# A four-layer graph network: layer 1's second pass one unit deeper, one of its one-hots moved to VectorE, and layer 3's compares read from PSUM

## The edit

In layer 1's second pass, everything from the product with node rows on runs one unit later. VectorE makes the fifth one-hot of a unit when it takes the unit, and GpSimd the first four; the end of the pipeline is written by a helper. In layer 3, the counts that the compares read lie in PSUM, and the one-hots are turned into a bf16 PSUM tile that ScalarE copies with one instruction.

```diff
+def drain(*parts):
+    for k in range(1, max(lag for _, lag in parts) + 1):
+        for of, lag in parts:
+            if lag >= k:
+                of(ITERS1 - 1, V - 1 + k - lag)
...
-        counts0, counts2 = PS[7][:, 0:P], PS[4][:, 0:P]
+        counts0, counts2, counts3 = PS[7][:, 0:P], PS[4][:, 0:P], PS[7][:, 0:P]
+        turned3_ps = PS[6][:, 0:H * P // 2].bitcast(BF16)
... GpSimd, one_hots1
-                    for q in range(H):
+                    for q in range(H - 1):
... TensorE, messages1
-                    for of, lag in ((turn_hot, 1), (add_own, 1), (sum_up1, 3)):
+                    for of, lag in ((turn_hot, 1), (add_own, 2), (sum_up1, 4)):
... TensorE, turn3
-                    last = nc.tensor.matmul(PS[6 + q // 4][:, q % 4 * P:q % 4 * P + P], onehotb[:, u % 2 * H + q, :],
-                                            identb[:, :], start=True, stop=True)
+                    last = nc.tensor.transpose(turned3_ps[:, q * P:q * P + P], onehotb[:, u % 2 * H + q, :], identb[:, :])
... ScalarE, messages1
-                    for of, lag in ((turned_hot, 1), (soft_tail, 2)):
+                    for of, lag in ((turned_hot, 1), (soft_tail, 3)):
... ScalarE, turned3
-                last = nc.scalar.activation(to[:, 0:512], PS[6][:, :], ACT.Copy)
-                if MINE3[u] > 4:
-                    last = nc.scalar.activation(to[:, 512:640], PS[7][:, 0:P], ACT.Copy)
-                last.then_inc(s_turned3, 1)
+                n_turned = MINE3[u] * P
+                nc.scalar.activation(to[:, 0:n_turned], turned3_ps[:, 0:n_turned], ACT.Copy).then_inc(s_turned3, 1)
... VectorE, take_payload
-                v.tensor_tensor(key[:, u * H:u * H + H], ring1[u][:, :, D + 2], s_shift[:, at], ALU.subtract)
-                v.tensor_scalar(payS[:, at, :], ring1[u][:, :, D + 1:D + 3], 1.0, None, ALU.mult
+                done(v.tensor_tensor(key[:, u * H:u * H + H], ring1[u][:, :, D + 2], s_shift[:, at], ALU.subtract))
+                v.tensor_scalar(payS[:, at, :], ring1[u][:, :, D + 1:D + 3], 1.0, None, ALU.mult)
+                done.wait()
+                v.tensor_scalar(hot1[u][:, H - 1, :], iota[:, 0:P], key[:, u * H + H - 1:u * H + H], None, ALU.is_equal
                                 ).then_inc(s_took, 1)
... VectorE, messages1
-                    for of, lag in ((take_payload, 0), (add_pre, 2), (soft, 3), (add_up1, 4)):
+                    for of, lag in ((take_payload, 0), (add_pre, 3), (soft, 4), (add_up1, 5)):
... VectorE, layer 3
+            v.tensor_copy(counts3, iota[:, 0:P])
-                v.tensor_tensor(to, iota[:, 0:P].unsqueeze(1).to_broadcast([P, w, P]),
+                v.tensor_tensor(to, counts3.unsqueeze(1).to_broadcast([P, w, P]),
-                step(v.tensor_tensor(hi_oh[:, 0:w, :], iota[:, 0:NB].unsqueeze(1).to_broadcast([P, w, NB]),
+                step(v.tensor_tensor(hi_oh[:, 0:w, :], counts3[:, 0:NB].unsqueeze(1).to_broadcast([P, w, NB]),
```

More of the change, by code:

```diff
@@ L911, in _ @@
             repeat(pe, ITERS1, messages1)
[L912 to L915, removed]
+            drain((turn_hot, 1), (add_own, 2), (sum_up1, 4))
             def update(i):
@@ L1192, in _ @@
             repeat(act, ITERS1, messages1, done, peel=2)
-            soft_tail(ITERS1 - 1, V - 2)
-            turned_hot(ITERS1 - 1, V - 1)
-            soft_tail(ITERS1 - 1, V - 1)
+            drain((turned_hot, 1), (soft_tail, 3))
             def update(i):
@@ L1683, in _ @@
             repeat(dve, ITERS1, messages1, done, peel=2)
[L1684 to L1693, removed]
+            drain((add_pre, 3), (soft, 4), (add_up1, 5))
             dve.wait_ge(s_acc1, UNITS)
```

## What the kernel has to compute

```python
# layer 1: an edge network, summed by source node
edge_features = concatenate([h[src], h[dst], edge_attr], axis=-1)
messages = softplus(edge_features @ W1 + b1) @ W2 + b2
aggregated = segment_sum(messages, src, num_segments=6250)

# layer 3: attention with 4 heads, a softmax over the edges of each dst
hh = (h @ weight).reshape(6250, 4, 32)
alpha = leaky(einsum(hh[src], a_i) + einsum(hh[dst], a_j))
e = exp(alpha - segment_max(alpha, dst)[dst])
alpha = e / (segment_sum(e, dst)[dst] + 1e-16)
out = segment_sum(hh[dst] * alpha[:, :, None], dst)
```

## Where the time went without the edit

| | |
|---|---|
| median of 3 executions | 5299.18 us (5298.54 to 5305.39) |
| profiled execution, its span | 5310.49 us, 5308.7 us |
| busy share of the span | POOL 66%, DVE 57%, PE 54%, ACT 26% |
| layer 1, 2520 to 3180 us: ScalarE's first copy of a unit (L1175) | 163 times in 660 us, so 4.05 us a unit |
| there: a GpSimd one-hot (L590, `onehot<-iota,key`) | 698 ns, five a unit |
| there: DMA engines' mean busy share on the loads' queue | 37.0% |
| one-hots of 128x640 with the counts in PSUM (L1471, elsewhere) | 817 ns |
| layer 3: GpSimd's gathers (L643) x306 | 297.4 us busy, 86.5 us idle before them |

### Its profile

The page is one execution under the profiler, slowest core; times in us unless marked ns, Lnnn a source line. Parts: engine busy times, 40 slices in busy tenths (PEclk is TensorE's granted clock), DMA queues, the critical chain, the costliest instruction groups (busy, mean ns, idle before and its releaser), DMA issues.

```text
span 5308.7 us, 88912 instructions
## 1 busy us (share of the span) xinstructions
PE 2870.2 (54%) x17803; PEld 2421.0 (46%) x17804; DVE 3029.5 (57%) x8954; ACT 1403.6 (26%) x3758; POOL 3516.4 (66%) x4307
## 2 busy tenths in 40 slices
PE   5655545450566666665777775215555555435540
PEld 1444434340366666665666775214444444324430
DVE  6755555558422222223677776526666666649995
ACT  1000000001222222221677774313333333331110
POOL 1777777770177777777888880037777777557763
PEclk7776666665888888888999997555555555568785
DMA  2122222220033333333333330052222222210001
GB/s 62 44 51 52 52 52 52 52 52 6 24 101 99 100 99 99 99 100 88 87 84 85 84 85 4 12 71 52 52 52 52 52 52 52 35 29 3 3 3 37
DMA packets 368367, 301.46 MB, mean 57 GB/s; under 512 B 89220, under 2 KB 326484, under 8 KB 367814
## 3 DMA queue, kind: packets, MB, share of 16 engines
q0 software_dynamic: 92960, 164.77, 12.5%
q1 hardware_dynamic: 271268, 134.99, 10.9%
q10 hardware_dynamic: 4098, 1.25, 0.1%
HBM read 234.29 MB, written 69.71 MB: 57 GB/s over the span
## 4 chain that ended last, share of the span: by engine, by line
POOL 35%; issue 26%; PE 16%; DVE 9%; DMA 7%; ACT 3%; SPq 2%; POOLq 2%; DVEq 1%; ACTq 0%
POOL mrow L540 11%; POOL rows L540 10%; DMA messages<-mrow,pidx 6%; POOL messages L576 5%; POOL edge L643 5%; PE PS L889 4%; PE PS L901 3%; PE PS L876 2%; POOL idxs L516 1%; PE PS L804 1%; POOL mrow L651 1%; ACT turned L1176 1%; DMA score<-small 1%; PE PS L680 1%; PE PS L700 1%
## 5 line engine op out<-in xcount | busy, mean ns | idle before, releaser
L576 POOL DMA_INDIRECT messages<-mrow,pidx x830 | 816.4, 984 | 331.3 <-issue 247.2
L540 POOL DMA_INDIRECT rows<-table,idxs x840 | 804.5, 958 | 308.5 <-issue 203.1
L540 POOL DMA_INDIRECT mrow<-table,idxs x830 | 795.5, 958 | 229.3 <-issue 202.5
L822 PE MATMUL PS<-ident,onehot 128*128 128x128 f32 x830 | 237.8, 319 | 375.1 <-DVE onehot L1471 364.9
L1604 DVE TENSOR_SCALAR mrow<-pay 128x10 f32 (+1 forms) x166 | 27.3, 164 | 713.6 <-DMA messages<-mrow,pidx 713.6
L1463 DVE TENSOR_TENSOR ACC<-ACC,PS 128x129 f32 x830 | 239.7, 289 | 333.3 <-PE PS L730 231.3
L1471 DVE TENSOR_TENSOR onehot<-PS,dst_rel 128x640 f32<-128x640 f32 x474 | 387.1, 817 | 15.2 <-PE PS L865 3.1
L643 POOL DMA_INDIRECT edge<-table,idxs x306 | 297.4, 972 | 86.5 <-issue 77.6
L889 PE MATMUL PS<-Hn,turned 128*128 x1680 | 233.5, 287 | 163.6 <-ACT turned L1176 163.6
L822 PEld LDWEIGHTS PS<-ident,onehot 128*128 128x128 f32 x830 | 132.2, 159 | 404.9 <-DVE onehot L1471 205.3
L730 PE MATMUL PS<-rows,onehot 128*128 128x129 f32 x840 | 171.9, 375 | 234.9 <-DMA rows<-table,idxs 143.8
(11 more groups left out here) (462 smaller groups left out, 8756.9 us busy)
## 6 DMA issues: line engine op xcount, KB each, us to landing
edge<-in_edge_attr_dram SPq DMA_DIRECT2D x830, 64.0 KB
rows<-messages SPq DMA_DIRECT2D x280, 66.0 KB
mrow<-messages SPq DMA_DIRECT2D x280, 66.0 KB, 1.9
pay<-messages SPq DMA_DIRECT2D x280, 66.0 KB, 1.9
rows<-table,idxs POOLq DMA_INDIRECT x840, 2.5
mrow<-table,idxs POOLq DMA_INDIRECT x830
messages<-mrow,pidx POOLq DMA_INDIRECT x830
edge<-table,idxs POOLq DMA_INDIRECT x306, 2.4
```

Source lines behind the costliest of these rows:

```text
L540: nc.gpsimd.indirect_dma_start(rings[h // 2][:, j % R, 0:width], None, table[:, :], bass.IndirectOffsetOnAxis(idxs[:, j:j + 1], 0)).then_i ...
L576: nc.gpsimd.indirect_dma_start(messages[:, :], bass.IndirectOffsetOnAxis(pidx[:, j:j + 1], 0), mrow[:, j, :], None, bounds_check=E - 1, oo ...
L822: nc.tensor.transpose(turn_ps(q)[:, 0:P], onehot[:, h * H + q, :], ident[:, :])
```

## On the chip

The kernel now needs 0.57% more time.

The changed kernel takes 5329.51 us, median of 5 (5326.85 to 5340.3), beside 5301.27 us of the kernel before, median of 5. The ratio is 1.0057, interval 1.0046 to 1.0068: 28 us slower. The two halves of the change go opposite ways. From the first to the last of the 168 copies of turned one-hots, layer 1's second pass took 671.4 us before (2529.1 to 3200.5) and 713.6 us after (2530.2 to 3243.8), 4.02 and 4.27 us a unit: 42 us lost. From the first to the last of the 306 gathers, layer 3 took 401.5 us before (4751.9 to 5153.4) and 385.2 us after (4798.3 to 5183.5): 16 us won.

What follows compares the result with a forecast made beforehand. The prediction took layer 1's six-slot load loop as the bound: its terms summed to 8.0 us over two units, 4.0 a unit, leaving about 8 us of gain, with layer 3 likeliest 0: 5291 us, range 5225 to 5345.

Steps and rivals of the forecast that it cites:

- the old waits: Layer 1's second pass: TensorE's 0.94 us a unit for ScalarE's copy and VectorE's 0.99 for products, both taken out.
- The loop through the six slots: Layer 1's second pass: each slot held a unit longer, so reloading it takes back nearly the whole possible 126 us gain.
- that loop, put at 8.0 us: Layer 1's second pass: take, one-hot, add and softplus, sum, hand-overs, issues, landing over two units; 4.0 us a unit.
- the sum: Layer 1's loop: TensorE sums unit n-4 after VectorE's softplus step, about 1.4 us, before the load for n+2 starts.
- the 1.62 put down for add and softplus: Layer 1's loop: VectorE's add and softplus step together, from 2808.75 to 2810.37.
- the 2.4: Layer 1's loop: five load issues for a unit, about 2.4 us, ahead of a landing of 1.9 us.
- about 8 us won: Layer 1's second pass: what is left of the gain once the loop holds a unit at 4.0 us.
- the old unit: Layer 1's second pass before the change: 4.05 us a unit on average, with no engine filling it.
- the extra one-hot: Layer 1's second pass: one more one-hot made by VectorE, 0.2 us, while GpSimd makes four instead of five.
- layer 3: Compares about as long from PSUM as SBUF (817, 822 ns); GpSimd's index copies may shorten: 0 to 8 us, likeliest 0.
- The rival in the prediction: Layer 1's last load lands late: loop 8.6 us, 4.3 a unit, kernel 5341 us; slower by over 0.2% given 0.32.

## Afterwards

### Why the prediction was wrong

**The main cause.** Six load slots were too few for a pass one unit deeper. Each slot is held a unit longer, so taking unit n+2 waits, through the load, for work that starts with taking unit n. That loop took 8.46 us for two units, 4.23 us a unit, where a unit had taken 4.02; layer 1's pass grew from 671.4 to 713.6 us. With a unit's five loads issued as one of the same bytes (some of its rows those of a neighbouring tile), this deeper kernel fell from 5329.51 to 5254.0 us. The shallow one, with layer 1's pass as before and only layer 3 changed, stayed where it was: 5294.61 us, beside 5288.67 with five loads. About half of the loss came in with the one-hot that was moved to VectorE, which lies in this loop: with all five one-hots on GpSimd again the deeper kernel took 5310.08 us. No run gave the ring more slots.

**Right in part: the old waits go.** The prediction said that TensorE's wait for ScalarE's copy and VectorE's wait for the products would both vanish. VectorE's 139 us of waits for products (2560 to 3180 us) did vanish, and TensorE's for the copy fell from 149 to 28 us. But TensorE now waited 144 us for VectorE's add, for which the prediction had no term.

**Right: the loop through the six slots takes the gain back.** It was named as take, add, softplus step, sum, load, over two units, and the waits for loads appeared as said: from 1 to 144 us in the same stretch.

**Wrong: the length of that loop, put at 8.0 us.** This is the step that failed. The prediction let the sum start when VectorE's softplus step ends. In TensorE's program the product of a later unit stands ahead of that sum, and the product waits for VectorE's add to empty its PSUM banks. So not the rest of the softplus step (about 0.74 us of the 1.62 put down for add and softplus) but a hand-over of 0.24 and a product of 1.38 us lie in the loop, 0.88 us more. Waking VectorE after the landing took 0.24 us, which had no term either. Other terms were put too high: the sum took 1.13 us instead of 1.4, and the issues ahead of the last load 2.07 instead of 2.4. (The row cited for the 2.4 shows ten issues of two units together, not five. Five whole issues do take 2.40, but the landing is counted from the start of the last one.) Altogether it is 8.46 instead of 8.0 us, 0.23 a unit, 39 us over 168 units, of the 50 between about 8 us won and 42 lost in layer 1. Of the rest, about 5 us are the old unit, put at 4.05 and measured at 4.02 us, and about 7 us the stretch from 2580 to 2640 us, where the granted clock was 0.86 and units took 4.84 us. That the order of TensorE's work sets this length is read from the trace, where the sum starts at 2806.34 us, behind the product that started at 2805.13 and 0.72 us after the softplus step has ended (2805.62). Putting the sum ahead of the product gave 5337.43 us, but by a new limit: sum, product, add and softplus step then formed a loop of 4.21 us in each unit. The mis-sized loop turned 8 us faster into 28 us slower.

**Right in size: the extra one-hot.** It was put at 0.2 us; it took 0.29 us, overlapped so that the next instruction began 0.21 after it. Made on GpSimd again, in the deeper kernel, it gave back 0.11 us a unit where the granted clock was 1.00 in both (2700 to 3180 us), half of 0.21 in a loop of two units.

**Wrong in size: layer 3.** The prediction allowed 0 to 8 us, likeliest 0, since the compare takes as long from PSUM as from SBUF. It does (819 ns against 822), but the engine that set the pace was GpSimd. With layer 3's part of the change alone the kernel took 5288.67 us beside 5304.27. GpSimd's index copies fell from 392 to 197 ns (51 of them, 10 us), and its gathers of scores from 972 to 948 ns (306, 7 us), which makes up the 16 us. A copy of 0.69 us had ended together with a compare that reads two SBUF operands; with one operand in PSUM it took 0.19 inside a compare of the same length. For the gathers the trace points to the compares too: before, those that ran beside one took 985 ns on average and up to 1587, the others 949; after the change none took over 973. The new way of turning the one-hots in layer 3 was not run apart from the compares. Layer 3's gain hides part of the miss in layer 1. The Trainium skill's "GPSIMD Engine Reference", Specifications, says that GpSimd's interfaces to SBUF are shared with VectorE and contended by instructions with two SBUF inputs; the trace agrees.

**The rival in the prediction was near.** It had the loads landing late, a loop of 8.6 us and 5341 us. The loop was nearly that long, though the landing was not late (1.9 us, as before): the length came from TensorE's order.

### What to carry to other kernels

When a software pipeline is made deeper and its ring of buffers stays the same, add up the loop from taking a unit to taking the one that reuses the freed slot: every wait, the issues, the landing, divided by the units it spans. Walk it along each engine's program order, since an instruction that merely stands ahead of a link is part of the loop. Work moved to an engine inside the loop lengthens it, here by 0.11 us a unit, even if that engine has idle time. If loads are in the loop, fewer and larger ones can shorten it: five loads joined into one of the same bytes took 76 us off the deeper kernel here, and nothing measurable off the shallow one, whose loads were not in the loop that set its time. (Some of the joined rows were those of a neighbouring tile, so this prices the loads and is not yet a usable kernel.) The Trainium skill's "DMA: Bandwidth & Descriptors", Rules for kernel authors, advises joining small transfers; the trace of the deeper kernel agrees, and the shallow one shows that it need not pay.

### What the runs showed of the hardware

A load of 330 KB landed 3.1 us after its issue and one of 66 KB 1.9 us after, so five times the bytes cost 1.2 us, less than the 2.07 us between the first and the last of five issues. The Trainium skill's "DMA: Bandwidth & Descriptors", Anatomy of one DMA, fits for DMAs issued by GpSimd a time of 2.0 us plus the bytes at 436 GB/s; from that the larger load would be 2.8 us, an estimate. Here, issued by SyncE, it was 3.1, and the measurement decides.

TensorE also computed slower after longer waits. With six loads a unit it idled 2.75 us before a product, and that product took 2.50 us instead of 1.38. The granted clock over it was 0.50, the lower of its two levels, 1.2 in place of 2.4 GHz, and over the 200 us around it 0.84. The changed kernel itself had such a stretch: between 2580 and 2640 us its granted clock was 0.86, a product that followed a wait of 2.50 us took 2.03 us, and units took 4.84 us instead of 4.23.
